# Head pairs with both token tiles in the second attention, earlier turns in the last attention, and routing weights turned two chunks sooner

## The chip, the cores and the metric

The kernel runs on all 8 cores of one Trainium2 chip. Each pair of cores takes one of four batch elements; the two cores of a pair compute the same hidden states for all 256 tokens through the layers up to the last attention, and there each keeps its own 128 tokens as queries. No data goes between cores. The metric is the device time in microseconds (us) of the slowest of the eight cores. PE is TensorE, PEld its weight loads, DVE VectorE, ACT ScalarE, POOL GpSimd, SP SyncE, which issues the DMAs.

## The reference, cut to what matters

Eight layers follow one another, each on the normed output of those before, added to it. The change touches moe1, attn2, moe2 and attn3.

```python
x = x + _L0_xattn_ref(...)     # fp8 product with the context
x = x + _L0_ffn_ref(...)       # ternary FFN
x = x + _L1_xattn_ref(...)     # "attn1"
x = x + _L1_ffn_ref(...)       # "moe1": 8 experts of 176, top 2
x = x + _L2_xattn_ref(...)     # "attn2", below
x = x + _L2_ffn_ref(...)       # "moe2": 32 experts of 96, top 8 with a threshold
x = x + _L3_xattn_ref(...)     # "moe3": expert by token id, weights are the context
x = x + _L3_ffn_ref(...)       # "attn3" (16 causal heads of 16) and "moe4" (4 of 512, top 2)

# attn2: 16 heads; the query products are folded with the key's, so a head's query has 64 + 64 rows
scores = (einsum('bhqd,bkhd->bhqk', q_nope, k_nope) + einsum('bhqr,bkr->bhqk', q_rope, k_rope)) * scale
attn = softmax(where(good, scores, NEG))          # good depends on the token, not on the head
out = einsum('bhqk,bkhd->bqhd', attn, v).reshape(b, lq, H * HD) @ W_o

# moe1, moe2: y = sum over experts of  cw[t, e] * (silu(x Wg_e) * (x Wu_e)) Wd_e
# attn3: attn = softmax(where(causal, q k^T * scale, -inf)); x = residual + (attn v) Wo^T
```

## The kernel before, in words

Every engine has its own instruction stream, written out by hand, and semaphores order them. An engine works its stream in order: a wait holds up all that stands behind it. The layers run one after the other. Between two layers DVE works out the norm's statistics, POOL the inverse root, DVE the normed `xn`, PE turns it; meanwhile PE issues products of zeros (`idle_products`, bf16, 128x512), whose results nobody reads.

**A mixture of experts (moe1, moe2).** The hidden width is cut into chunks of 128 rows (11 in moe1, 24 in moe2). `gate_up(c)` is 12 PE products in fp32r (high and low parts of weights and activations, line 1104), for gate and up; it needs the low part of the weights, which POOL subtracts (`low_gate`, line 489; `low_down`, line 495) after ACT has rounded the high part (`high_gate`, `high_down`). ACT takes Silu of the gate and copies the up part, DVE multiplies both by the routing weight, `down(c)` is 6 products into bank 7 (line 1118). DVE computes the routing weights from the router's logits, with `cw_ready` as the last step (line 1694). They must then be turned (`turn_cw` on PE, line 931), copied by ACT (`turn_back_cw`, line 617), and spread over the partitions by a product with a 0/1 matrix (`spread_cw`, line 943), before DVE can make the first hidden values. PE runs `LEAD` chunks of `gate_up` ahead of `down` (4 in moe1, 6 in moe2), then `turn_cw`, then three `spread_cw`. ACT does `turn_back_cw` ahead of the Silu of chunk `LEAD`.

**attn2.** The queries of the 16 heads are made in 8 head pairs for all 256 tokens (two tiles of 128). A pair passes through: PE products into a bank (`fill2`, kinds "own" and "rope"); DVE reads the own part times cosine (line 1840) and the rope part times sine (`read_rope`, line 1827); POOL (for pairs 0 and 1 DVE, `rotate`, line 1849) adds the two (line 545); ACT rounds the high part (`query_hi`, line 763), POOL (pairs 0 and 1: DVE, `query_lo`, line 1853) subtracts the low part (line 550), which counts up `q2_split`. Four pair slots are in use at a time. Eight steps i (`QUADS`) then handle four heads' worth of score rows each: 12 score products on PE (line 1197), DVE adds the mask and takes the maximum of each (`masked`, line 1814, four instructions), ACT takes four exponentials (line 790), DVE multiplies by the reciprocal sum into `E` (line 1883, `attn2_p_ready`), PE turns `E` (line 1215), ACT and DVE move it, PE forms the outputs (line 1230) and, one step later, their product with `Bo` (line 1241). Score banks alternate, so scores of step i wait for line 1883 of step i - 2. In the kernel before, step i takes token tile `i % 2` and the two head pairs `2 * (i // 2)` and the next. `FILLS` says which later fills PE issues in which step; DVE reads the fills of a step after that step's `masked` and line 1883.

**attn3.** Four steps of four heads. ACT's exponentials go to `E`, PE turns them (`turn_exps3`, line 1305), DVE and ACT move the turned values to `ET` (`move_turned3`, lines 1954 and 857), PE forms the outputs (`outputs3`, line 1332), DVE multiplies by the reciprocal sums, which PE has spread (`spread_sums3`, line 1316; `move_scale3`, line 1961; `outputs3` on DVE, line 1968), and PE projects (`project3`, line 1339). There are two `ET` buffers and, for steps 0 to 2, one pair of banks to turn into. When the last projection is done, the norm of moe4 begins.

Of the kernel before, what the change touches and what calls it, by code (L numbers as in the profile page):

```python
# [128 lines left out]
FILLS = {0: (("own", 4, 4), ("own", 5, 5)), 1: (("rope", 2, 7),), 2: (("own", 6, 7),), 3: (("own", 7, 7),), 4: (("rope", 3, 7),)}  # L129
FIRST_FILLS = (("own", 0, 4), ("rope", 0, 7), ("own", 1, 5), ("own", 2, 2), ("own", 3, 3), ("rope", 1, 6))  # L130
# [35 lines left out]
def build(nc, a, out):  # L166
    ctx = ExitStack()
    with ctx:
# [66 lines left out]
        oT = [big([P, 8, P]) for _ in range(NT)]  # L235
# [24 lines left out]
        o3T, scale3 = ([small([P, P]) for _ in range(2)] for _ in range(2))  # L260
# [217 lines left out]
        def _(pool):  # L478
# [95 lines left out]
        def _(act):  # L574
# [208 lines left out]
            for i in range(QUADS + 3):  # L783
# [69 lines left out]
            def move_turned3(p):  # L853
                act.wait_ge(sem("attn_e_turned"), QUADS + p + 1)
                if p >= 2:
                    act.wait_ge(sem("attn_o_done"), QUADS + p - 1)
                A.copy(ET[p % 2][:, 4:8, :].rearrange("p j t -> p (j t)"), ps[:, turned_bank3(p) + 1, :]
# [33 lines left out]
        def _(pe):  # L891
# [9 lines left out]

            def idle_products(name):

                bank, n = IDLE[name]
                for _ in range(n):
                    pe.matmul(ps[:, bank, :], ident16[:, :], zero16[:, :], start=True, stop=True)  # L906
# [179 lines left out]
            def moe_matmuls(name):  # L1086
# [1044 lines left out]
```

## Time and profile before

| what | us |
| --- | --- |
| median of 3 runs (lowest, highest) | 315.04 (314.01, 315.32) |
| the profiled execution's own time | 314.17 |
| its span on the slowest core (core 5) | 312.4 |
| spans of the eight cores | 308.1 to 312.4 |
| PE / DVE / ACT / POOL busy, core 5 | 267.6 / 190.0 / 173.6 / 146.4 |
| moe1, first `gate_up` to last `down` | about 56 to 85 |
| attn2, first score product to last | 96.5 to 136.8 |
| moe2, first `gate_up` | 154.9 |
| attn3, last projection | 265.1 |

The span runs from the first to the last instruction; the execution's own time holds some 1.8 us more around it. The granted clock is the share of full TensorE speed that the throttle let through, so 1.00 is 2.4 GHz and 0.50 is 1.2 GHz.

### The profile page before, as it was taken

What the parts mean: (1) busy time and instruction counts of PE and PEld (TensorE: products, weight loads), DVE (VectorE), ACT (ScalarE), POOL (GpSimd) and SP (SyncE); (2) the same over time, 40 slices, a digit from 0 to 9 for tenths busy, and PEclk for the clock granted to TensorE, in tenths of its full rate; (3) what the DMA queues carried; (4) which work ended last, traced back from release to release, by engine and by line L of the source; (5) the groups of instructions that cost most, each with busy time, mean ns of one, the idle gap of its engine ahead of it and who ended that gap; (6) DMA issues with size and microseconds to landing.
All of it is one profiled execution on the core that took longest, in us unless ns stands there. A gap on an engine that the chain in (4) does not pass through costs nothing. (4 is left out here: it accounts for less than half of the span.)

```text
span 312.4 us, 5231 instructions; the slowest of 8 cores (308.1 to 312.4 us)
## 1 busy us (share of the span) xinstructions
PE 267.6 (86%) x1808; PEld 214.6 (69%) x1808; DVE 190.0 (61%) x513; ACT 173.6 (56%) x420; POOL 146.4 (47%) x141
## 2 busy tenths in 40 slices
PE   1078899879987789999887999998998887899996
PEld 0034655869955677866586999996785755588885
DVE  4777777977649768583555856557566674541121
ACT  1588656746214646665694666660653871466641
POOL 2000004579305532604177888972555700099960
PEclk9998999999999789999999999999999999999999
DMA  6999930176570000000127465448209200888300
GB/s 185 240 280 331 305 136 1 52 195 201 118 261 2 0 0 2 3 0 2 50 65 211 130 178 178 117 123 252 84 8 301 98 1 2 222 285 285 118 0 19
DMA packets 14061, 39.37 MB, mean 126 GB/s; under 512 B 2715, under 2 KB 4763, under 8 KB 13819
## 3 DMA queue, kind: packets, MB, share of 16 engines
q1 hardware_dynamic: 14035, 39.04, 41.4%
q8 instruction: 15, 0.25, 0.3%
q14 instruction: 11, 0.09, 0.1%
HBM read 38.90 MB, written 0.13 MB: 125 GB/s over the span
## 5 line engine op out<-in xcount | busy, mean ns | idle before, releaser
L489 POOL TENSOR_TENSOR rounded<-raw,rounded 128x512 fp32r<-128x512 f32 (+1 forms) x43 | 51.1, 1190 | 37.6 <-ACT rounded L583 37.6
L1104 PE MATMUL ps<-x_hi,rounded 128*128 128x256 f32 x312 | 52.3, 290 | 2.0 <-POOL rounded L489 1.5
L1104 PEld LDWEIGHTS ps<-x_hi,rounded 128*128 128x128 f32 x312 | 42.9, 191 | 3.3 <-POOL rounded L489 1.3
L483 POOL TENSOR_TENSOR rstd<-rtmp,neghalf 128x2 f32<-128x2 f32 (+1 forms) x10 | 6.8, 680 | 81.0 <-DVE rtmp L1432 62.3
L1118 PE MATMUL ps<-rounded 128*128 128x256 f32 x258 | 37.2, 285 | 1.4 <-ACT rounded L718 0.7
L1118 PEld LDWEIGHTS ps<-rounded 128*128 128x128 f32 x258 | 33.5, 191 | 2.3 <-issue 1.9
L730 ACT ACTIVATE big<-ps 128x256 f32<-128x256 f32 x43 | 16.6, 387 | 31.3 <-PE ps L1104 31.2
L495 POOL TENSOR_TENSOR rounded<-raw,rounded 128x256 fp32r<-128x256 f32 x43 | 31.8, 740 | 3.1 <-ACT rounded L589 3.1
L1104 PE MATMUL ps<-x_lo,rounded 128*128 128x256 f32 x156 | 31.5, 283 | 0.0
L583 ACT CAST rounded<-raw 128x512 fp32r<-128x512 f32 (+1 forms) x43 | 25.3, 594 | 0.0
L1104 PEld LDWEIGHTS ps<-x_lo,rounded 128*128 128x128 f32 x156 | 24.3, 191 | 0.1
L906 PE MATMUL ps<-zero,ident 128*128 128x512 bf16 x92 | 24.4, 416 | 0.0
L565 POOL TENSOR_TENSOR rounded<-big,rounded 128x1024 fp32r<-128x1024 f32 x10 | 23.5, 2370 | 0.8 <-ACT rounded L826 0.8
L2017 DVE SCALAR_TENSOR_TENSOR small<-ps,cw,small 128x256 f32<-128x256 f32 x16 | 7.7, 484 | 26.2 <-ACT small L879 26.1
L1377 PE MATMUL ps<-rounded,x_hi 128*128 128x512 f32 x64 | 22.2, 431 | 0.1
L1197 PE MATMUL ps<-KT_hi,rounded 128*128 128x256 f32 x64 | 16.1, 330 | 6.3 <-DVE big L1883 4.0
L1783 DVE CAST rounded<-ps 128x512 fp32r<-128x512 f32 (+1 forms) x18 | 12.2, 676 | 13.8 <-PE ps L1118 13.5
L790 ACT ACTIVATE ps<-ps,nmx 128x256 f32<-128x256 f32 x32 | 14.3, 446 | 11.2 <-DVE nmx L1814 11.1
L1777 DVE TENSOR_TENSOR ps<-ps,big 128x512 f32<-128x512 f32 (+1 forms) x18 | 12.2, 678 | 12.5 <-PE ps L943 8.7
L1814 DVE CUSTOM_DVE_ANT_0 ps<-ps,out 128x256 f32<-128x256 f32 x32 | 12.8, 452 | 10.2 <-PE ps L1197 10.1
L1197 PEld LDWEIGHTS ps<-KT_hi,rounded 128*128 128x128 f32 x64 | 12.2, 218 | 8.9 <-DVE big L1883 5.9
L589 ACT CAST rounded<-raw 128x256 fp32r<-128x256 f32 x43 | 18.0, 419 | 0.0
(312 smaller groups left out, 599.5 us busy)
## 6 DMA issues: line engine op xcount, KB each, us to landing
raw<-in_moe_w SPq DMA_DIRECT2D x35, 384.0 KB, 3.8
big<-in_moe_w SPq DMA_DIRECT2D x10, 768.0 KB, 8.5
raw<-in_moe_w SPq DMA_DIRECT2D x6, 768.0 KB, 7.7
big<-in_Wo SPq DMA_DIRECT2D x1, 2048.0 KB, 16.2
raw<-in_moe_w SPq DMA_DIRECT2D x8, 256.0 KB, 2.6
big<-in_WuqT SPq DMA_DIRECT2D x1, 768.0 KB, 10.8
big<-in_w1T SPq DMA_DIRECT2D x1, 704.0 KB, 8.4
big<-in_w3T SPq DMA_DIRECT2D x1, 704.0 KB, 11.3
```

The source lines that it names most:

```text
L489: G.tensor_tensor(gate_lo[n % GATE_SLOTS][:, 0:width], raw[:, n % RAW, 0:width], gate_hi[n % GATE_SLOTS][:, 0:width].bitcast(F32), ALU.sub ...
L495: G.tensor_tensor(down_lo[n % DOWN_SLOTS], raw[:, n % RAW, gate_width(n):chunk_width(n)], down_hi[n % DOWN_SLOTS].bitcast(F32), ALU.subtra ...
L565: G.tensor_tensor(gu4_lo[u % SPLIT4], unit_parts(u)[0], gu4_hi[u % SPLIT4].bitcast(F32), ALU.subtract).then_inc(sem("gu4_split"), 1)
L583: A.copy(gate_hi[n % GATE_SLOTS][:, 0:width], raw[:, n % RAW, 0:width]).then_inc(sem("gate_hi_made"), 1)
L589: A.copy(down_hi[n % DOWN_SLOTS], raw[:, n % RAW, gate_width(n):chunk_width(n)]).then_inc(sem("down_hi_made"), 1)
L730: ins = A.activation(kept_sg[:, c % KEPT, :], ps[:, bank, 0:T], ACT.Silu)
L790: ins = A.activation(score, score, ACT.Exp, bias=nmx[:, i % 2, h:h + 1], scale=-1.0, accum_out=esum[:, i % 2, h:h + 1])
L906: pe.matmul(ps[:, bank, :], ident16[:, :], zero16[:, :], start=True, stop=True)
L1104: ins = pe.matmul(ps[:, c % GU_BANKS, j * T:(j + 1) * T], w[j][:, k, :], v[:, k, :], start=(i == 0), stop=(i == len(passes) - 1))
L1118: ins = pe.matmul(ps[:, 7, t * D:(t + 1) * D], h[i % 2][:, at:at + P], w, start=False, stop=False, skip_group_check=True)
L1197: ins = pe.matmul(o, q[:, (2 * g + h // 2) % 4, h % 2, tt * P:(tt + 1) * P], k[:, :], start=(j == 0), stop=(j == 2))
L1377: ins = pe.matmul(ps[:, u % SLOT_BANKS4, :], v[:, k, 0:P], w[u % SPLIT4][:, k, :], start=(i == 0), stop=(i == len(passes) - 1))
```

## The change

1. **attn2 by head pairs.** Step i takes head pair i with both token tiles, in place of two pairs with one tile. So step 0 needs pair 0 alone, and step i waits for `q2_split >= i + 1`. On DVE the first `masked` comes before `query_lo(1)` and the rope half of pair 3; the own part of pair 5 is read in step 1 and not in step 0 (`FILLS_TO_READ`). POOL's add for pair 2 waits only for that pair's rope half (`rope2_read`). Each `oT` belongs to one step, and the product with `Bo` is two instructions per step as before.
2. **Products of zeros in attn2.** PE issues 4 ahead of the scores of step 1, and 8 ahead of those of step 2.
3. **attn3.** The exponentials of steps 2 and 3 are turned ahead of `outputs3(1)`, into banks 0/1 and 2/3; the turned values of step 3 have a buffer of their own, in `small`. The spread sums of steps 2 and 3 go to banks 4 and 5. DVE's order follows.
4. **moe1 and moe2.** `turn_cw` stands ahead of `gate_up(LEAD - 2)` on PE, and `turn_back_cw` ahead of the Silu of chunk `LEAD - 2` on ACT. `spread_cw` stays where it is.

```diff
...
 FILLS = {0: (("own", 4, 4), ("own", 5, 5)), 1: (("rope", 2, 7),), 2: (("own", 6, 7),), 3: (("own", 7, 7),), 4: (("rope", 3, 7),)}
+FILLS_TO_READ = {**FILLS, 0: FILLS[0][:1], 1: FILLS[0][1:] + FILLS[1]}
...
         ET = [big([P, 8, P]) for _ in range(2)]
-        oT = [big([P, 8, P]) for _ in range(NT)]
+        oT = [big([P, NT, P]) for _ in range(QUADS)]
...
         hT4 = [small([P, 2, P], at=10 * 1024 if j == 0 else None) for j in range(2)]
-        o3T, scale3 = ([small([P, P]) for _ in range(2)] for _ in range(2))
+        ET3 = [*ET, ET[0], small([P, 8, P], at=4 * 1024)]
+        o3T, scale3 = ([small([P, P], at=12 * 1024 + (2 * n + j) * 512) for j in range(2)] for n in range(2))
...
         def turned_bank3(p):
-            return 0 if p == QUADS3 - 1 else 4
+            return (4, 4, 0, 2)[p]
         def scale_place3(p):
-            return ps[:, 6, P:2 * P] if p < 2 else ps[:, 2 * (p % 2) + 1, 0:P]
+            return ps[:, 6, P:2 * P] if p < 2 else ps[:, 2 + p, 0:P]
...
             for g in range(1, PAIRS // 2):
-                pool.wait_ge(sem("q_fill_read"), fills_read(next(f for f in ALL_FILLS if f[:2] == ("rope", g))))
                 for hp in (2 * g, 2 * g + 1):
+                    if hp == 2:
+                        pool.wait_ge(sem("rope2_read"), 1)
+                        pool.wait_ge(sem("q2_ready"), 2)
+                    else:
+                        pool.wait_ge(sem("q_fill_read"), fills_read(next(f for f in ALL_FILLS if f[:2] == ("rope", g))))
...
                 pool.wait_ge(sem("q2_ready"), 2 * g + 2)
+                pool.wait_ge(sem("q2_split"), 2 * g)
...
                     n, bank = m["first"] + c, c % GU_BANKS
-                    if c == LEAD[name] and name != "moe3":
+                    if c == LEAD[name] - 2 and name != "moe3":
...
                     if hp >= 4:
-                        act.wait_ge(sem("attn_s_ready"), NT * (hp - 4) // 2 + NT)
+                        act.wait_ge(sem("attn_s_ready"), hp - 3)
...
                 if 0 <= p < QUADS:
-                    g, tt = p // 2, p % 2
                     act.wait_ge(sem("attn_o_done"), p + 1)
-                    A.copy(oT[tt][:, 2 * g:2 * g + 2, :].rearrange("p j t -> p (j t)"), ps[:, 6, tt * T:(tt + 1) * T]
+                    A.copy(oT[p].rearrange("p j t -> p (j t)"), ps[:, 6, p % 2 * T:(p % 2 + 1) * T]
...
                     for c in range(1, LEAD[name]):
+                        if c == LEAD[name] - 2:
+                            turn_cw(name)
                         gate_up(c)
-                    turn_cw(name)
...
                 if i < QUADS:
-                    tt, g = i % 2, i // 2
...
                         pe.wait_ge(sem("q_own_saved"), len(ACT_FILLS))
+                    if i == 2:
+                        pe.wait_ge(sem("q_fill_read"), fills_read(("rope", 1, 6)))
+                        zero_products(6, 8)
...
                         pe.wait_ge(sem("attn2_p_ready"), i - 1)
+                    if i == 1:
+                        pe.wait_ge(sem("q_fill_read"), fills_read(("rope", 0, 7)))
+                        zero_products(7, 4)
+                    pe.wait_ge(sem("q2_split"), i + 1)
                     for h in range(4):
-                        o = head_scores(i, h)
-                        if tt == 0 and h % 2 == 0:
-                            pe.wait_ge(sem("q2_split"), 2 * g + h // 2 + 1)
+                        o, tt = head_scores(i, h), h // 2
                         for j, (q, k) in enumerate(((q_hi, KT_hi), (q_hi, KT_lo), (q_lo, KT_hi))):
-                            ins = pe.matmul(o, q[:, (2 * g + h // 2) % 4, h % 2, tt * P:(tt + 1) * P], k[:, :],
+                            ins = pe.matmul(o, q[:, i % 4, h % 2, tt * P:(tt + 1) * P], k[:, :],
...
                     if i >= Y_FROM and p < QUADS:
-                        tt = p % 2
                         pe.wait_ge(sem("attn2_oT_ready"), p + 1)
-                        for k in (p // 2 * 2, p // 2 * 2 + 1):
-                            ins = pe.matmul(ps[:, 7, tt * D:(tt + 1) * D], oT[tt][:, k, :], Bo[:, k, :], start=False,
+                        for tt in range(NT):
+                            ins = pe.matmul(ps[:, 7, tt * D:(tt + 1) * D], oT[p][:, tt, :], Bo[:, p, :], start=False,
...
                     pe.wait_ge(sem("attn3_v_moved"), 1)
-                elif turned_bank3(p) == 0:
-                    pe.wait_ge(sem("attn3_scale_moved"), p)
-                else:
+                elif p == 1:
...
                     pe.wait_ge(sem("attn3_k_moved"), QUADS3)
-                if p == 1:
+                elif p == 1:
                     pe.wait_ge(sem("attn3_oT_ready"), 1)
+                else:
+                    pe.wait_ge(sem("attn3_et_dve"), 2)
...
             spread_sums3(1)
+            turn_exps3(2)
+            turn_exps3(3)
...
             spread_sums3(2)
-            turn_exps3(2)
+            spread_sums3(3)
             project3(1)
-            turn_exps3(3)
-            spread_sums3(3)
...
             dve.wait_ge(sem("q_filled"), ALL_FILLS.index(rope1) + 1)
-            read_rope(1, rope1[2], (2,))
-            query_lo(1)
-            read_rope(1, rope1[2], (3,)).then_inc(sem("q_fill_read"), 1)
+            read_rope(1, rope1[2], (2,), 2).then_inc(sem("rope2_read"), 1)
...
                     dve.wait_ge(sem("attn_s_ready"), i + 1)
-                    masked(i, out01[:, i % 2, :], SCALE2)
+                    masked(i, lambda h: out01[:, h // 2, :], SCALE2)
...
                                     ).then_inc(sem("attn2_p_ready"), 1)
-                for f in FILLS.get(i, ()):
+                if i == 0:
+                    query_lo(1)
+                    read_rope(1, rope1[2], (3,)).then_inc(sem("q_fill_read"), 1)
+                for f in FILLS_TO_READ.get(i, ()):
...
             outputs3(0)
-            move_scale3(1)
...
             sums3(2)
+            move_scale3(1)
+            move_turned3(2)
+            sums3(3)
+            move_turned3(3)
...
             move_scale3(2)
-            move_turned3(2)
-            sums3(3)
             move_scale3(3)
-            move_turned3(3)
...
```

`zero_products(bank, n)` is the loop of `idle_products` with its bank and count as arguments. Left out above are the `ET3[p]` in place of `ET[p % 2]` in the moves and outputs of attn3, the mask as a function of the head, and renamed variables.

## Rows read from the trace of the kernel before

**Rows 1.** Cores view: span and mean granted clock of single cores.

```profile
core 0: 311.6 us, clock 0.973
core 1: 308.1 us, clock 1.000
...
core 5: 312.4 us, clock 0.984
```

**Rows 2.** Timeline, core 5, start of moe1: start us, us, engine, line, [idle before <-releaser].

```profile
58.48 0.17 DVE L1694 TENSOR_TENSOR cw_parts<-ps,cw_parts 128x16 bf16<-128x16 f32 x1
...
60.95 0.74 PE L1104 MATMUL ps<-x_hi,rounded 128*128 128x256 f32 x4 [0.54 <-POOL rounded L489]
...
62.49 0.28 PE L931 MATMUL ps<-ident,cw_parts 128*128 128x128 bf16 x2
...
64.48 0.83 PE L943 MATMUL ps<-cwT,owner 128*128 128x256 bf16 x6 [1.71 <-ACT cwT L617]
```

**Rows 3.** Timeline, core 5, start of moe2.

```profile
160.43 0.22 DVE L1694 TENSOR_TENSOR cw_parts<-ps,cw_parts 128x64 bf16<-128x64 f32 x1
...
165.22 0.28 PE L931 MATMUL ps<-ident,cw_parts 128*128 128x128 bf16 x2
...
167.22 0.83 PE L943 MATMUL ps<-cwT,absorbed 128*128 128x256 bf16 x6 [1.71 <-ACT cwT L617]
```

**Rows 4.** Windows view, core 5, inside moe2: busy of each engine, PE clock, DMA.

```profile
180.00:190.00 10.00, 10.00 (x86) 9.89 (x85) 6.25 (x10) 6.79 (x19) 8.79 (x10) 1.00 0.60 183
```

**Rows 5.** Timelines, core 1, start of attn2: PE, then DVE, then POOL.

```profile
94.91 0.35 PE L1197 MATMUL ps<-KT_hi,rounded 128*128 128x256 f32 x1
...
98.19 0.39 PE L1197 MATMUL ps<-KT_hi,rounded 128*128 128x256 f32 x1 [2.33 <-DVE rounded L1853]
...
96.49 0.88 DVE L1827 TENSOR_TENSOR big<-ps,qsin 64x256 f32<-64x256 f32 x2
...
99.32 0.43 DVE L1814 CUSTOM_DVE_ANT_0 ps<-ps,out 128x256 f32<-128x256 f32 x1 [0.28 <-PE ps L1197]
...
102.37 0.43 DVE L1814 CUSTOM_DVE_ANT_0 ps<-ps,out 128x256 f32<-128x256 f32 x1 [0.20 <-PE ps L1197]
...
104.07 1.22 DVE L1883 TENSOR_TENSOR big<-ps,ersum 128x1024 f32<-128x1024 f32 x1
105.33 1.78 DVE L1827 TENSOR_TENSOR big<-ps,qsin 64x256 f32<-64x256 f32 x4
107.32 0.43 DVE L1814 CUSTOM_DVE_ANT_0 ps<-ps,out 128x256 f32<-128x256 f32 x1 [0.21 <-PE ps L1197]
...
99.18 2.50 POOL L545 TENSOR_TENSOR big<-big 64x512 f32<-64x512 f32 x2 [1.60 <-DVE big L1827]
```

**Rows 6.** Windows view, core 5, two stretches of attn2.

```profile
102.60:105.30 2.70, 2.70 (x14) 2.52 (x14) 1.22 (x2) 2.68 (x10) 0.73 (x2) 0.59 0.00 0
108.50:111.60 3.10, 3.09 (x13) 3.06 (x14) 1.69 (x5) 0.63 (x4) 1.18 (x1) 0.50 0.00 0
```

**Rows 7.** Score products (line 1197) on cores 0, 1 and 5: durations ns min/median/max, first and last start us.

```profile
L1197 PE MATMUL ps<-KT_hi,rounded x64: 277/283/472, 96.3 to 134.1; 128*128 128x256 f32 x64
...
L1197 PE MATMUL ps<-KT_hi,rounded x64: 278/283/472, 94.9 to 132.6; 128*128 128x256 f32 x64
...
L1197 PE MATMUL ps<-KT_hi,rounded x64: 274/283/775, 96.5 to 136.8; 128*128 128x256 f32 x64
```

**Rows 8.** Timeline, core 5, TensorE in attn3.

```profile
256.46 0.42 PE L1316 MATMUL ps<-ident,rs 128*32 128x128 f32 x8
...
258.52 0.67 PE L1332 MATMUL ps<-big 128*32 128x128 f32 x16 [1.63 <-DVE big L1954]
...
260.27 0.60 PE L1339 MATMUL ps<-big,small 128*128 128x256 f32 x2
...
261.91 0.66 PE L1332 MATMUL ps<-big 128*32 128x128 f32 x16
...
265.09 0.70 PE L1339 MATMUL ps<-big,small 128*128 128x256 f32 x2 [0.50 <-DVE small L1968]
```

More of the change, by code:

```diff
@@ L854, in move_turned3 @@
                 act.wait_ge(sem("attn_e_turned"), QUADS + p + 1)
-                if p >= 2:
+                if p == 2:
                     act.wait_ge(sem("attn_o_done"), QUADS + p - 1)
-                A.copy(ET[p % 2][:, 4:8, :].rearrange("p j t -> p (j t)"), ps[:, turned_bank3(p) + 1, :]
+                A.copy(ET3[p][:, 4:8, :].rearrange("p j t -> p (j t)"), ps[:, turned_bank3(p) + 1, :]
                        ).then_inc(sem("attn_et_act"), 1)
@@ L900, in turn_xn, with zero_products, idle_products @@
                             ins.then_inc(sem("xn_turned"), 1)
-            def idle_products(name):
-                bank, n = IDLE[name]
+            def zero_products(bank, n):
                 for _ in range(n):
                     pe.matmul(ps[:, bank, :], ident16[:, :], zero16[:, :], start=True, stop=True)
+            def idle_products(name):
+                zero_products(*IDLE[name])
             def residual_first(stream, tiles):
@@ L1219, in _ @@
                 if 0 <= p < QUADS:
-                    tt = p % 2
+                    half = p % 2
                     pe.wait_ge(sem("attn_et_act"), p + 1)
@@ L1225, in _ @@
                         pe.wait_ge(sem("attn2_oT_ready"), p)
-                    turned = ET[tt].rearrange("p (h c) t -> p h c t", c=KD)
+                    turned = ET[half].rearrange("p (h c) t -> p h c t", c=KD)
                     for e in range(2):
-                        o = ps[e * KVC:(e + 1) * KVC, 6, tt * T:(tt + 1) * T].rearrange("p (j t) -> p j t", t=P)
+                        o = ps[e * KVC:(e + 1) * KVC, 6, half * T:(half + 1) * T].rearrange("p (j t) -> p j t", t=P)
                         for c in range(KD):
@@ L1237, in _ @@
                     if i >= Y_FROM and p < QUADS:
-                        tt = p % 2
                         pe.wait_ge(sem("attn2_oT_ready"), p + 1)
-                        for k in (p // 2 * 2, p // 2 * 2 + 1):
-                            ins = pe.matmul(ps[:, 7, tt * D:(tt + 1) * D], oT[tt][:, k, :], Bo[:, k, :], start=False,
+                        for tt in range(NT):
+                            ins = pe.matmul(ps[:, 7, tt * D:(tt + 1) * D], oT[p][:, tt, :], Bo[:, p, :], start=False,
                                             stop=False, skip_group_check=True)
@@ L1331, in outputs3 @@
                     for c in range(KD):
-                        ins = pe.matmul(ps[h * HP3:(h + 1) * HP3, 6, 0:P], v3[:, c, head3(p, h), :], ET[p % 2][:, h * KD + c, :],
+                        ins = pe.matmul(ps[h * HP3:(h + 1) * HP3, 6, 0:P], v3[:, c, head3(p, h), :], ET3[p][:, h * KD + c, :],
                                         start=(c == 0), stop=(c == KD - 1))
@@ L1813, in masked @@
                     score = head_scores(i, h)
-                    ins = V.tensor_tensor_reduce(out=score, in0=score, in1=left_out, scale=-scale, scalar=-3.0 * NEG, op0=ALU.add,
+                    ins = V.tensor_tensor_reduce(out=score, in0=score, in1=left_out(h), scale=-scale, scalar=-3.0 * NEG, op0=ALU.add,
                                                  op1=ALU.min, accum_out=nmx[:, i % 2, h:h + 1])
@@ L1819, in masked, with read_rope @@
                 ins.then_inc(sem("attn_max_ready"), 1)
-            def read_rope(j, bank, hps):
+            def read_rope(j, bank, hps, last=None):
+                last = 2 * j + 1 if last is None else last
                 for hp in hps:
@@ L1828, in read_rope @@
                                               qsin[rows, :], ALU.mult)
-                        if (hp, h) != (2 * j + 1, 1):
+                        if (hp, h) != (last, 1):
                             ch.do(ins)
@@ L1941, in row_max3 @@
                 dve.wait_ge(sem("attn_s_ready"), QUADS + i + 1)
-                masked(i, causal01[:, :], SCALE3)
+                masked(i, lambda h: causal01[:, :], SCALE3)
             def sums3(p):
@@ L1950, in move_turned3 @@
                 dve.wait_ge(sem("attn_e_turned"), QUADS + p + 1)
-                if p >= 2:
+                if p == 2:
                     dve.wait_ge(sem("attn_o_done"), QUADS + p - 1)
                 banks = slice(turned_bank3(p), turned_bank3(p) + (1 if p in ACT_TURNED3 else 2))
-                V.tensor_copy(ET[p % 2][:, 0:4 * (banks.stop - banks.start), :].rearrange("p j t -> p (j t)"),
+                V.tensor_copy(ET3[p][:, 0:4 * (banks.stop - banks.start), :].rearrange("p j t -> p (j t)"),
                               ps[:, banks, :].rearrange("p a n -> p (a n)")).then_inc(sem("attn3_et_dve"), 1)
```

## The prediction

> **What bounds the kernel now.** I read the cores view first, then TensorE's busy time by stage in the windows view, then the timeline of each stage the change touches, and the chain that ended last. The cores differ: the fastest, core 1, spans 308.1 us at a granted clock of 1.000, the slowest, core 5, 312.4 at 0.984, and core 0 311.6 at 0.973 [rows 1]. The slowest core is the metric, so I follow all three. Inside a mixture of experts PE is busy 10.00 of 10.00 us and POOL 8.79 [rows 4]: PE is the bound there, and what is taken off PE's idle time at the start of the stage comes off the end. In attn2 no engine is full; a loop of PE's scores, DVE's masks and DVE's multiplication sets the pace. In attn3 it is a chain of short steps that passes between PE, DVE and ACT. The change works on idle time at the start of moe1 and moe2, at the start of attn2, and in the second half of attn3.
>
> **Routing weights, moe1 and moe2.** PE turns the weights after the whole lead and then idles 1.71 us until ACT has copied them [rows 2, 3]; ACT stands behind the Silu, copies and rounding of the last lead chunks. In moe1 the turning starts at 62.49 and the spreading at 64.48; in moe2 at 165.22 and 167.22. The weights were ready at 58.65 and 160.65. In the new order PE turns them two chunks sooner. A chunk of `gate_up` is 1.4 to 1.5 us, and so the new places are about 58.8 and 161.3, both behind the weights, by 0.15 and 0.6 us. Should DVE be that much late, all of the remaining lead on PE waits behind `turn_cw`, but PE then idles for POOL anyway (0.54 us ahead of the chunk at 60.95 [rows 2]), which hides both such a delay and the 0.28 us of turning. ACT's copy (0.4 us) moves ahead of one Silu; POOL's low parts are made from raw data rounded earlier and do not wait for it yet. The spreading then begins where the turning began: 64.48 - 62.49 = 2.0 us, and 167.22 - 165.22 = 2.0 us. DVE's first hidden values must follow: in moe1 DVE builds the mask of attn2 until about 63.2, the weights are spread at about 62.9, and three passes of 0.7 us bring the high part at 65.4, while PE spreads, adds the residual and runs a chunk until 65.8. So nothing is late. What could take some back is POOL, which is 88% busy [rows 4]; bounds for each stage are 1.5 (POOL's wait of 0.54 comes a second time) and 2.0. I take 2.0 twice: **4.0 us**.
>
> **attn2 by head pairs, the undisturbed case.** On core 1, step 0's scores start at 94.91, PE then waits 2.33 us for pair 1's low part, goes on at 98.19, and `masked(0)` starts at 99.32; `masked(1)` at 102.37, `masked(2)` at 107.32 [rows 5]. New order, from the same 94.91: twelve score products at 0.12 us each and 0.2 us to DVE give 96.5. DVE is in the rope half of pair 2 until 97.4 [rows 5], so `masked(0)` starts at 97.4 (1.9 sooner) and ends at 99.0. Then DVE does the low part of pair 1 (0.7), the rope half of pair 3 (0.9) and the own part of pair 4 (0.7), until 101.3. Scores 1 wait for that low part, 99.7, and are with DVE at 101.4: `masked(1)` is 0.9 sooner. `masked(1)` to the start of line 1883 takes 104.07 - 102.37 = 1.7 and line 1883 takes 1.22 [rows 5]: 104.4. Now DVE has both the own part of pair 5 (0.7, moved here) and the rope half of pairs 4 and 5 (1.78) before `masked(2)`: 106.9, where it was 107.32, so 0.4 of the lead is left; scores 2, released at 104.4, would be there by 106.1. So DVE has become what is late. `masked(2)` to scores 3 and the later steps keep their pace of about 4.8 us, since they hold the same instructions. The fill of own 6 on PE waits for that rope read, and the turning of step 0 stands behind it, but not scores 3. I take **0.5 us**, bounds 0 (the moved read costs all) and 1.0 (`masked(1)`'s lead stays).
>
> **Does the supply of pairs hold?** POOL's two adds take 2.50 us, 1.25 each [rows 5]. Pair 2 is added from 97.6, pair 3 after DVE's read, 100.6 to 101.9, ACT rounds in between, and the low part of pair 2 is there at 103.2, against 104.4 where scores 2 want it. Slack 1.2 us; for pair 4 I get 1.3 by the same steps, for pair 6 0.4, hidden by PE, which is full in step 5. DVE's low part of pair 1 starts within 0.1 us of the end of POOL's add.
> The Trainium skill (SBUF — State Buffer, section "SBUF: two separate sides") says that a DVE instruction with two SBUF inputs and a GpSimd instruction reading SBUF lock each other out for the whole instruction. By that, `query_lo(1)` could stand up to one add late, and the 0.5 would be gone, which is the lower bound above; no row here shows a DVE instruction held for a whole POOL instruction.
>
> **The clock in attn2.** Core 5 has the same instructions as core 1, but its granted clock was 0.59 and 0.50 in two stretches, that is partly and wholly at 1.2 GHz, after PE had idled [rows 6]. From first to last score product core 5 took 136.8 - 96.5 = 40.3 us, core 0 134.1 - 96.3 = 37.8, core 1 132.6 - 94.9 = 37.7 [rows 7]; core 5 paid 2.6. The new order takes away the idle 2.33 us, and 4 products of zeros (about 0.9 us at 0.22 each) fill the wait ahead of scores 1, 8 (1.8) the one ahead of scores 2. On core 1's times the fills of step 0 end at 98.3, the four at 99.2, before 99.7; the rope fill ends at about 102.3, the eight at 104.1, before 104.4. Both are hidden, at nothing, by 0.5 and 0.3 us. At 1.2 GHz they cost twice, 1.8 and 3.5, and the cover is gone: with fills and scores also doubled, scores 2 come up to 5 us later, a loss of about 1 against core 5 now. I take the upper level held: **2.6 more on core 5, nothing on cores 0 and 1**. The bounds are -1 and 2.6.
>
> **attn3.** After spreading the sums of step 1 at 256.46, PE waits until 258.52 for DVE's double move of step 1 [rows 8]. Now PE turns step 2 at 256.85 and step 3 at 257.8 (about 1.0 each; the exponentials of step 3 end at 257.5), outputs 1 follow at 258.8, 0.3 later than now, the two spreads (0.4 each) at 259.2 and 259.6, projection 1 at 260.0. DVE moves step 2 at 258.0 and step 3 at 259.0, then makes outputs 1 ready at 259.95 and moves the scale of step 2 by 260.25. Outputs 2 start at 260.4, where they were at 261.91 [rows 8]. From there to projection 3 it was 265.09 - 261.91 = 3.2; 0.25 of it was DVE's move of step 3 in the way, which is done by then, so 2.95: 263.35. **1.7 us**, bounds 1.0 and 2.0. moe4's norm follows at once, and its weights' queue is released by the same outputs, so it moves too; the change adds no DMA.
>
> **The sum.** Common: 4.0 + 0.5 + 1.7 = 6.2. Core 5: 312.4 - 6.2 - 2.6 = 303.6. Core 1: 301.9. Core 0: 311.6 - 6.2 = 305.4, which becomes the slowest, as its clock was lost elsewhere. The span falls 312.4 - 305.4 = 7.0, and the profiled execution's own time of 314.17 becomes 307.2. The median of the runs was 0.87 above that execution, so I forecast 315.04 - 7.0 = **308.0**; the likeliest case alone spans 306.5 to 309.5.
>
> **The rivals.**
> (a) The clock falls in attn2 all the same, and reaches the products of zeros. For it: core 5 lost it there, and so did others. Against: the longest idle stretch is gone. Core 5 then gains 6.2 or, at the bound, 5.2: 308.9 to 309.9. Chance 0.17.
> (b) The turning two chunks sooner is not worth it, since POOL, not ACT, then holds PE: up to 4.0 is lost, 312.0. Against: POOL's later low parts lead PE by over 1 us. 0.05.
> (c) attn3's gain is lost in DVE's new order, where two moves come ahead of outputs 1: 309.7. 0.07.
> (d) The slower side: pairs are wanted one per step, and DVE, POOL, ACT and POOL again pass them on. If each low part came later than line 1883 of two steps before, every step from 2 to 7 would wait. To eat 7.0 and 1.6 more it must be 1.4 us in each of six steps, beyond the slack of 0.4 to 1.3; then some 317. POOL is free half the time in attn2, which speaks against it. 0.04.
> (e) More than the sum, because less idle also keeps the clock at the starts of moe1 and moe2: 306.0 or less, 0.09.
> The forecast holds 0.58. The range 305.5 to 310.5 takes in the forecast, (a), (c) and most of (e). A measurement of this kernel can tell about 0.5% (1.6 us) from no change. Faster by more than that are all but (d) and some of (b): 0.93; same 0.03; slower 0.04.
>
> **What would show it.** `spread_cw` right behind the last lead chunk, with no idle for line 617; `masked(0)` 2.5 us after the first score product and `masked(2)` 12.0 after it, on all cores; clock 1.00 in attn2; first to last score product near 37 on every core; turnings of steps 2 and 3 of attn3 side by side and 1.7 less from 256.46 to the last projection. Wrong would be: a wait of PE for POOL's line 550 in attn2, products of zeros at double length ahead of scores 2, or POOL's line 489 ahead of `gate_up` after the spreading.

## The result, and the profile after

The changed kernel took 0.9671 of the time of the kernel before, 95% interval 0.9588 to 0.9754. On 315.04 us that is 304.7 us, with 302.1 to 307.3 for the interval. The three executions that were compared took 304.69, 304.72 and 306.11 us; they are few, as executions in which one half of the chip was disturbed are left out of every comparison of times here (the stages of experiment 7 are read from such an execution, ahead of the 271 us at which its disturbance begins). A later comparison of the same kernel, with five executions, gave 0.9711 (0.9677 to 0.9745), or 305.9 us. The forecast was 308.0 with a range from 305.5: the sign is right, the gain is larger than forecast, and the time of the first comparison lies 0.8 us below the range. That of the later one lies 0.4 inside it, but 2.1 below the forecast.

The cores view of the changed kernel's profiled execution (span, mean granted clock), which took 306.11 us where 307.2 was forecast, and then TensorE's row of the page:

```profile
core 0: 302.5 us, clock 0.994
core 1: 302.8 us, clock 0.994
core 2: 304.3 us, clock 0.989
core 3: 302.2 us, clock 1.000
core 4: 301.9 us, clock 0.994
core 5: 302.7 us, clock 0.989
core 6: 302.9 us, clock 0.994
core 7: 304.2 us, clock 0.994
```

```profile
PE 270.7 (89%) x1820; PEld 215.9 (71%) x1820; DVE 189.8 (62%) x513; ACT 173.6 (57%) x420; POOL 146.5 (48%) x141
```

The 12 more TensorE instructions than the 1808 before are the zero products. The fastest core went from 308.1 [rows 1] to 301.9, which is 6.2 less: the forecast's common part to the tenth. That the two spans agree so closely is in part luck, since core 4 lost some clock before attn1 and core 1 had lost none before; the lengths of the stages below add up to the same 6.2 (2.0 + 2.0 + 0.6 + 1.6). The slowest went from 312.4 to 304.3, which is 8.1 less. The spread between cores went from 4.3 to 2.4. So the two parts of the forecast have to be judged apart: what the instructions do in the new order, and what the clock does on some of the cores.

**Routing.** The timeline of core 2 at the start of moe1 (start us, us, engine, line, idle before and its releaser), TensorE and then VectorE:

```profile
59.01 0.40 PE L1113 MATMUL ps<-x_lo,rounded 128*128 128x256 f32 x2
59.25 0.28 PE L940 MATMUL ps<-ident,cw_parts 128*128 128x128 bf16 x2
59.34 0.72 PE L1113 MATMUL ps<-x_hi,rounded 128*128 128x256 f32 x4
...
61.38 0.74 PE L1113 MATMUL ps<-x_hi,rounded 128*128 128x256 f32 x4 [0.36 <-POOL rounded L491]
...
62.92 0.83 PE L952 MATMUL ps<-cwT,owner 128*128 128x256 bf16 x6
...
58.90 0.17 DVE L1707 TENSOR_TENSOR cw_parts<-ps,cw_parts 128x16 bf16<-128x16 f32 x1
```

The weights were ready at 59.07 and turned at 59.25, with no idle time. The spreading follows the last lead chunk without the 1.71 us of [rows 2], and POOL's wait has gone down from 0.54 to 0.36, since the turning took place ahead of it. From the first `gate_up` product to the first spreading product it was 8.62 us on every core and is 6.63 on every core. In moe2 12.35 became 10.36, on the cores that kept their clock there; core 0 before and cores 2, 5 and 7 after show 0.4 to 0.6 more. That is 2.0 and 2.0.

**attn2.** Its start on core 1, TensorE and then VectorE, to be laid beside [rows 5]:

```profile
93.72 0.36 PE L1211 MATMUL ps<-KT_hi,rounded 128*128 128x256 f32 x1
...
96.94 1.03 PE L911 MATMUL ps<-zero,ident 128*128 128x512 bf16 x4
98.51 0.39 PE L1211 MATMUL ps<-KT_hi,rounded 128*128 128x256 f32 x1 [0.54 <-DVE rounded L1868]
...
100.91 1.89 PE L911 MATMUL ps<-zero,ident 128*128 128x512 bf16 x8
103.22 0.39 PE L1211 MATMUL ps<-KT_hi,rounded 128*128 128x256 f32 x1 [0.42 <-DVE big L1896]
...
96.21 0.43 DVE L1828 CUSTOM_DVE_ANT_0 ps<-ps,out 128x256 f32<-128x256 f32 x1
...
100.24 0.43 DVE L1828 CUSTOM_DVE_ANT_0 ps<-ps,out 128x256 f32<-128x256 f32 x1 [0.16 <-PE ps L1211]
...
103.79 1.78 DVE L1842 TENSOR_TENSOR big<-ps,qsin 64x256 f32<-64x256 f32 x4
105.61 0.43 DVE L1828 CUSTOM_DVE_ANT_0 ps<-ps,out 128x256 f32<-128x256 f32 x1
```

`masked(0)`, `masked(1)` and `masked(2)` start 2.5, 6.5 and 11.9 us after the first score product; the forecast's steps gave 2.5, 6.5 and 12.0. The 2.33 us of idle time is 0.54, and both groups of zero products end before what they cover. The score products of cores 1 and 5 (durations in ns, first and last start) answer to [rows 7]:

```profile
L1211 PE MATMUL ps<-KT_hi,rounded x64: 277/283/469, 93.7 to 130.8; 128*128 128x256 f32 x64
```

```profile
L1211 PE MATMUL ps<-KT_hi,rounded x64: 274/283/466, 93.2 to 130.3; 128*128 128x256 f32 x64
```

Both take 37.1, and so do the other six. The longest product has fallen from 775 ns to 466 on core 5: none ran at the lower clock.

**attn3.** Core 2, TensorE, to be laid beside [rows 8]:

```profile
249.99 0.42 PE L1329 MATMUL ps<-ident,rs 128*32 128x128 f32 x8
250.34 1.97 PE L1316 MATMUL ps<-ident,big 128*128 128x128 f32 x16
252.24 0.66 PE L1345 MATMUL ps<-big 128*32 128x128 f32 x16
252.70 0.64 PE L1329 MATMUL ps<-ident,rs 128*32 128x128 f32 x16
253.41 0.70 PE L1352 MATMUL ps<-big,small 128*128 128x256 f32 x2
254.04 0.67 PE L1345 MATMUL ps<-big 128*32 128x128 f32 x16
...
257.00 0.70 PE L1352 MATMUL ps<-big,small 128*128 128x256 f32 x2 [0.50 <-DVE small L1984]
```

From the spreading of step 1 to the last projection it was 265.09 - 256.46 = 8.63 [rows 8] and is 257.00 - 249.99 = 7.01: 1.6 less.

### The profile page after: what moved, and what is told of

Its sections match the earlier page's. It is cut to its first block, busy times and chain, and to the rows that moved or that the text cites. A ratio compares the mean times of both kernels' runs of the same rounds, so it can differ in the third digit from the quotient of the medians.

```text
span 304.3 us, 5257 instructions; the slowest of 8 cores (301.9 to 304.3 us)
## 1 busy us (share of the span) xinstructions
PE 270.7 (89%) x1820; PEld 215.9 (71%) x1820; DVE 189.8 (62%) x513; ACT 173.6 (57%) x420; POOL 146.5 (48%) x141
## 4 chain that ended last, share of the span: by engine, by line
PE 63%; DVE 17%; ACT 6%; issue 5%; DMA 3%; POOL 3%; SPq 1%; DVEq 0%
PE ps L1113 15%; PE ps L1127 8%; PE ps L1390 7%; PE ps L1406 5%; DMA big<-in_w3T 3%; PE ps L1211 3%; PE ps L1254 2%; DVE ps L1828 2%; PE ps L911 2%; PE ps L1244 2%; PE ps L922 2%; PE ps L952 1%; PE ps L1281 1%; POOL rstd L485 1%; DVE xn L1459 1%
## 5 line engine op out<-in xcount | busy, mean ns | idle before, releaser
L1113 PE MATMUL ps<-x_hi,rounded 128*128 128x256 f32 x312 | 53.4, 294 | 1.1 <-ACT x_hi L619 0.6
L1113 PEld LDWEIGHTS ps<-x_hi,rounded 128*128 128x128 f32 x312 | 44.1, 196 | 2.0 <-DVE x_hi L1480 0.8
L1127 PE MATMUL ps<-rounded 128*128 128x256 f32 x258 | 37.2, 285 | 1.4 <-ACT rounded L725 0.7
L911 PE MATMUL ps<-zero,ident 128*128 128x512 bf16 x104 | 27.8, 417 | 0.0
L911 PEld LDWEIGHTS ps<-zero,ident 128*128 128x128 bf16 x104 | 10.7, 108 | 13.1 <-issue 4.5
L572 POOL TENSOR_TENSOR rounded<-raw,rounded 128x1024 fp32r<-128x1024 f32 x6 | 14.4, 2416 | 6.2 <-ACT rounded L832 6.2
```

What stands on the lines that cost most here:

```text
L572: G.tensor_tensor(gu4_lo[u % SPLIT4], unit_parts(u)[0], gu4_hi[u % SPLIT4].bitcast(F32), ALU.subtract).then_inc(sem("gu4_split"), 1)
L1113: ins = pe.matmul(ps[:, c % GU_BANKS, j * T:(j + 1) * T], w[j][:, k, :], v[:, k, :], start=(i == 0), stop=(i == len(passes) - 1))
L1127: ins = pe.matmul(ps[:, 7, t * D:(t + 1) * D], h[i % 2][:, at:at + P], w, start=False, stop=False, skip_group_check=True)
```

## The experiments

Two measures are used. The first is the length of a stage on each core, read from the timelines: it says what an edit does to the schedule, and where a core lost clock. The second is the time, as a share of that of the kernel before, beside the mean over the compared executions of the slowest core's span: before it is 313.3 (16 executions; 313.2 to 313.8 in the later sets, of 10 to 15), after 303.4 (3) and in the repeat 304.6 (5), together 304.15, so 9.15 less. With 6.2 of it from the schedule, 3 us are to be explained.

The length given for moe1 runs from the first spreading product to the start of the last 30 `down` products, which stand in one row. It is 17.0 us on a core that lost nothing there. Before, it was 18.5 or 18.6 on cores 0, 3 and 6; after, 17.0 on all eight. The rows of the kernel before, core 0's first and last, then core 5's last (its first is in [rows 2]):

```profile
62.70 0.83 PE L943 MATMUL ps<-cwT,owner 128*128 128x256 bf16 x6 [1.71 <-ACT cwT L617]
...
81.27 3.93 PE L1118 MATMUL ps<-rounded 128*128 128x256 f32 x30
```

```profile
81.47 3.92 PE L1118 MATMUL ps<-rounded 128*128 128x256 f32 x30
```

Core 0 took 81.27 - 62.70 = 18.57 and core 5 81.47 - 64.48 = 16.99, both behind the same wait of 1.71.

**1. Routing undone in the changed kernel**

```
-                    if c == LEAD[name] - 2 and name != "moe3":
+                    if c == LEAD[name] and name != "moe3":
...
-                        if c == LEAD[name] - 2:
-                            turn_cw(name)
                         gate_up(c)
+                    turn_cw(name)
```

> The changed kernel with the turning of the routing weights put back to where it was, in moe1 and moe2. The two waits of 1.7 us for the copy come back: 2.0 us for each stage on every core, so from about 304.9 to 308.9 by the schedule alone. Theory A (those waits also let TensorE's clock fall now and then, in the stretch behind them): some cores show moe1 from first spreading to last down above 17.0 us and moe2 above 67.2, the slowest core pays 1.5 more, and the time is 310 to 311. Theory B (the extra gain of the changed kernel is chance, which cores fell in which execution): 308.9, and moe1 and moe2 at 17.0 and 67.2 on as many cores as in the changed kernel.

Measured: 0.9861 (0.9825 to 0.9897); slowest core 309.1, 4.9 above 304.15, where the schedule alone is 4.0. The waits are back (8.61 and 12.35), and moe1 took 18.5 us again, on cores 0, 2 and 3. That is theory A.

**2. Routing alone in the kernel before**, the same edit the other way.

> The kernel before with the routing weights turned two chunks sooner and nothing else. Schedule alone: 4.0 us less, 311.0. Theory A (the waits also cost clock): moe1 17.0 and moe2 67.2 on all eight cores, slowest core 1 to 2 us less again, 309 to 310. Theory B (chance): 311.0, with one to three cores above 17.0 in moe1.

Measured: 0.9835 (0.980 to 0.987); slowest core 308.1, 5.2 less than before, so 1.2 beyond the schedule. moe1 17.0 on all cores. In attn2, first to last score product took 37.7 or 37.8 on three cores, 39.1 or 39.2 on three and 40.4 on two, so the clock fell there as it did before the change.

**3. The routing waits filled with zero products in the kernel before, nothing moved**

```
                     turn_cw(name)
+                    for _ in range(7):
+                        pe.matmul(ps[:, 4, :], ident16[:, :], zero16[:, :], start=True, stop=True)
```

> The kernel before with 7 products of zeros (1.5 us) behind the turning of the weights in moe1 and moe2, in the 1.7 us in which TensorE waits for the copy. The schedule stays as it is. Theory A (idle there lets the clock fall): moe1 at 17.0 and moe2 at 67.2 on all cores, first spreading unmoved at 8.6 and 12.35 after the first gate_up, and 1 to 2 us off the time, 313 to 314. Theory B (chance): same time as before, 315, and one to three cores still above 17.0.

Measured: 0.9995 (0.9965 to 1.0025), slowest core 313.1, so the gain expected of theory A did not come in the time. moe1 took 17.0 on every core, so the clock's loss there is gone, but attn2 still took 39.1 to 40.4 on six cores, and one such core sets the end. The windows of core 0 (us, then busy us and instructions of PE, weight loads, DVE, ACT, POOL, then the granted clock, DMA) of experiments 1 and 3, around the wait (60 to 62.5) and behind it:

```profile
60.00:62.50 2.50, 1.13 (x11) 0.91 (x9) 1.54 (x2) 2.34 (x8) 2.50 (x4) 1.00 0.48 154
...
64.50:68.00 3.50, 3.50 (x17) 3.32 (x16) 3.36 (x6) 0.00 (x0) 1.49 (x2) 0.51 0.64 159
```

```profile
60.00:62.50 2.50, 2.45 (x17) 1.53 (x16) 1.55 (x2) 2.33 (x8) 2.50 (x4) 1.00 0.50 154
...
64.50:68.00 3.50, 3.50 (x29) 3.45 (x28) 3.36 (x6) 1.47 (x4) 1.75 (x3) 1.00 0.63 175
```

The stages begin within 0.02 us of each other on the two cores. PE was busy for 1.13 us of the 2.50 in one and for 2.45 in the other; behind it the clock is 0.51, that is 1.2 GHz for nearly all of the stretch, against 1.00, and the 3.5 us hold 17 products against 29. This is the loss of 1.5 us, and the wait of 1.7 us is what it follows. One such pair proves little, as 20 of 32 cores kept their clock behind the unfilled wait; the counts over all profiles, given with the step that failed, carry it.

**4. attn2's part alone**: the kernel before with the head pairs, the new places of DVE's reads and the zero products.

> The kernel before with the change of the second attention alone, its 12 products of zeros too. First to last score product 37.1 us on all cores, where it was 37.7 to 40.4. By the predicted sum the slowest core is one that lost its clock elsewhere, so 0.6 to 1.5 us less: 313.5 to 314.5. If most of the 3 us that the forecast missed lay here, 311.5 to 312.5.

Measured: 0.9898 (0.9869 to 0.9927), 3.2 us, the second of the two cases that were expected; slowest core 310.25, 3.1 less. attn2 took 37.1 on all cores. moe1 took 18.5 or more on cores 1, 2 and 6. As the schedule's part is 0.6, the clock in attn2 is worth 2.5 to the slowest core.

**5. The zero products of attn2 taken out of the changed kernel**

```
-                        zero_products(6, 8)
...
-                        zero_products(7, 4)
```

> The changed kernel without the 4 and the 8 products of zeros in the second attention. If they are hidden, as predicted, and only hold the clock: first to last score product stays 37.1 us on the cores that keep the clock, and the others show 38 to 40; the time rises from 304.9 to 306 or 307. Rival: the new order alone has taken the idle away, the products do nothing, 37.1 on all cores and the time the same. Second rival: they are on the path, and the time falls by up to 1 us without them.

Measured: 0.9726 (0.9665 to 0.9787), slowest core 304.6, as in the repeat of the changed kernel. Seven cores took 37.1 or 37.2; core 4 took 37.9, and its window beside that of core 5:

```profile
100.00:105.00 5.00, 2.80 (x13) 2.65 (x13) 4.53 (x13) 2.36 (x9) 2.50 (x3) 0.72 0.00 0
```

```profile
100.00:105.00 5.00, 2.10 (x15) 1.60 (x14) 4.81 (x14) 2.50 (x9) 2.50 (x3) 1.00 0.00 0
```

So the new order does nearly all of it without them. But it does so with nearly as much idle time left. TensorE on core 5:

```profile
97.79 0.35 PE L1209 MATMUL ps<-KT_hi,rounded 128*128 128x256 f32 x1 [1.48 <-DVE rounded L1866]
...
102.53 0.35 PE L1209 MATMUL ps<-KT_hi,rounded 128*128 128x256 f32 x1 [2.20 <-POOL rounded L557]
```

In the old order the two waits were 2.33 and 2.15 us (core 1 before); here they are 1.48 and 2.20. The second ended with DVE's line 1894, which was done at 102.43; the POOL instruction named in the row ended just after it, but the low part that these scores need was done at 101.2. Why the clock held on seven cores all the same is not shown. The zero products guard against a smaller fall, of 0.7 us, seen here on one core.

**6. The old order of attn2 with zero products in its two waits**: nine before the second half of step 0's scores, eight before those of step 2.

> The kernel before with products of zeros in the waits of the second attention, old order of the steps: 9 ahead of the second half of scores 0, and 8 ahead of scores 2. If attention's share of the missing gain is the clock: 37.7 us from first to last score product on all eight cores, where it was 37.7 to 40.4, and 2 to 3 us off the time, 312.5 to 313.5, nearly what the new order gives. If it is the new order itself: 315, unchanged.

Measured: 0.9969 (0.9938 to 1.0001), slowest core 312.3, 0.9 less and not the 2 to 3 expected. attn2 took 37.7 on all eight cores, so the falls are gone there and the old schedule's length is bare: the 0.6 to 37.1 is what the new order is worth by itself. moe1 took 18.5 on cores 3, 4 and 7.

**7. All the waits of 3 and 6 filled in the kernel before**: not one instruction of the computation moved.

> The kernel before with both sets of waits filled: the 7 products of zeros behind the turning in moe1 and moe2, and the 17 of the second attention. No instruction of the computation is moved. Filling the moe waits alone gave no time, as attention's falls hid it; if the two losses of clock add up in the slowest core, filling both takes 3 to 4 us off, 311.5 to 312.5. If only attention's counts, the same as with attention's alone.

Measured: 0.9897 (0.9849 to 0.9945), slowest core 309.9 (3 executions), so 3.3 us less, as expected. By the intervals it is 1.7 to 4.8 less, where 3 alone is between 0.8 more and 1.1 less, and 6 alone 0 to 2.0 less. All cores took 17.0 in moe1 and 37.7 in attn2. Experiment 3 alone gave 0.2 and 6 alone 0.9 by the slowest core: each leaves the other stage's losses, and the time is that of the worst core. In the mean of the eight spans, where one core's loss does not hide another's, the three are worth 0.6, 0.9 and 2.3, which comes nearer to adding up.

**8. attn3 undone in the changed kernel**

```
-            turn_exps3(2)
-            turn_exps3(3)
...
-            spread_sums3(3)
+            turn_exps3(2)
...
+            turn_exps3(3)
+            spread_sums3(3)
```

with VectorE's order and the tiles as before.

> The changed kernel with the last attention as before. From first query product to last projection 24.2 us where the changed kernel has 22.6, on every core, so 1.6 us more: 306.5. If its clock fell there too, more; the traces so far show no such core.

Measured: 0.9783 (0.9745 to 0.9822), slowest core 306.4, 2.2 above 304.15. From the first query product to the last projection 24.2 us again, against 22.6; the schedule accounts for 1.6, and the rest is within the intervals.

**9. The changed kernel again**, no edit.

> The changed kernel as it is, once more, beside the two below and for a closer ratio. The marks of its trace are expected as in its first profile: moe1 17.0 and attention 37.1 us on all cores. If the extra gain is the clock's, as the filled waits suggest, the time is again 304.5 to 305.5; if it was chance, nearer the forecast's 308.0.

Measured: 0.9711 (0.9677 to 0.9745), executions of 305.0 to 307.3, so somewhat above the 304.5 to 305.5 that were expected and below 308.0. Its stages have the same lengths as in the first profile; the falls that are left are at the start of moe2 (0.42 us on cores 0, 1 and 4) and before attn1.

**10. The own part of pair 5 read before `masked(1)` again**

```
-FILLS_TO_READ = {**FILLS, 0: FILLS[0][:1], 1: FILLS[0][1:] + FILLS[1]}
+FILLS_TO_READ = FILLS
```

> The changed kernel with the own part of pair 5 read in step 0 of the second attention, as before, and not in step 1. The forecast said that VectorE's total work up to the third masked() sets its start, so that the place of the read does not matter: 37.1 us from first to last score product, and the same time. If the place matters, up to 0.7 us either way.

Measured: 0.9696 (0.966 to 0.9732); attn2 took 36.9 on all cores, 0.2 less. VectorE on core 1 around `masked(1)`:

```profile
98.35 0.43 DVE L1828 CUSTOM_DVE_ANT_0 ps<-ps,out 128x256 f32<-128x256 f32 x1
...
101.54 1.29 DVE L1855 TENSOR_TENSOR big<-ps,qcos 128x512 f32<-128x512 f32 x2
102.75 0.42 DVE L1828 CUSTOM_DVE_ANT_0 ps<-ps,out 128x256 f32<-128x256 f32 x1
...
107.57 0.43 DVE L1828 CUSTOM_DVE_ANT_0 ps<-ps,out 128x256 f32<-128x256 f32 x1
```

`masked(1)` is 4.40 us after `masked(0)` instead of 4.03, so it is later by 0.4; but `masked(2)`, at 107.57, comes 9.22 after `masked(0)` instead of 9.40, and the stage is shorter: what stood ahead of `masked(2)` was the tighter place. The difference in the time is within the intervals.

**11. Three zero products more at the start of moe2**, two of them between the turning of `xn` and the router's products.

```
-IDLE = {... "moe2": (3, 11), ...}
+IDLE = {... "moe2": (3, 12), ...}
...
+            zero_products(3, 2)
```

> The changed kernel with three more products of zeros at the start of moe2, one ahead of the turning of xn and two between it and the router, where TensorE waits 0.3 and 0.5 us. Theory A (short idle stretches at a stage's start let the clock fall): first spreading 10.35 us after the first gate_up on all cores, where the changed kernel has 10.8 to 10.9 on three of them, and 0 to 0.5 us off the slowest core. Rival: the falls at that place stem from the second attention's tail and stay, on two to four cores.

Measured: 0.9692 (0.9661 to 0.9722). From the first `gate_up` product of moe2 to the spreading 10.35 on all eight cores, where the changed kernel had 10.8 or more on three. Windows of core 0 in the repeat (9) and in this run:

```profile
149.00:151.00 2.00, 2.00 (x11) 2.00 (x11) 1.57 (x10) 1.54 (x2) 0.00 (x0) 0.50 0.00 0
151.00:153.00 2.00, 2.00 (x14) 2.00 (x13) 1.73 (x12) 1.47 (x4) 0.71 (x1) 0.65 0.03 8
```

```profile
149.00:151.00 2.00, 2.00 (x19) 2.00 (x18) 1.75 (x10) 1.99 (x4) 0.00 (x0) 1.00 0.03 8
151.00:153.00 2.00, 1.67 (x14) 1.47 (x14) 1.76 (x12) 2.00 (x6) 1.47 (x2) 1.00 0.00 0
```

The fall is gone; the time can't be told from that of experiment 9.

**12. Edits 10 and 11 together, and the early idle stretches filled as well**: four more zero products ahead of `turn_hq(0)`, three behind ScalarE's first Silu of the dense layer, before its hidden values are waited for.

> The changed kernel with pair 5's own part read in step 0, the three products of zeros at the start of moe2, and 7 more in the first feed-forward layer: 3 ahead of the first query products, where TensorE waits 0.8 us, and 4 more ahead of the first turning, where it waits 0.95. If the rest of the cores' spread is clock lost between 20 and 50 us, the granted clock there is 1.00 on all cores, the marks are 36.9, 10.35 and 17.0, and the time is 0.5 to 1.5 us under the changed kernel's, 304 to 305. Rival: what spreads the cores there is the landing of the first loads, and the time is that of the changed kernel less the 0.2 us of the second attention.

Measured: 0.9643 (0.961 to 0.9676), four executions of 304.2 to 305.2, the slowest core 302.8 on average. The windows view from 30 to 35 us shows core 0 of the changed kernel and then core 1 of this one:

```profile
30.00:35.00 5.00, 4.78 (x36) 3.77 (x37) 3.98 (x17) 3.30 (x4) 0.00 (x0) 0.66 0.93 285
```

```profile
30.00:35.00 5.00, 4.37 (x40) 3.18 (x41) 4.33 (x13) 3.37 (x5) 0.00 (x0) 1.00 0.81 259
```

No core's clock fell between 29 and 40 us, where it had fallen on five cores in the changed kernel and on three in its repeat; on two cores it still fell at 22. Six of the eight cores have a mean clock of 1.000, the others 0.994, and the lengths of moe1, attn2, moe2 and attn3 are as short as any seen, on every core. It beats the kernel before by 3.6%. Against the changed kernel it is 0.7% by experiment 9, with intervals that just part, and 0.3% by the first comparison, with intervals that overlap. Which of its edits brings it was not separated.

## Why the prediction was right and where it went wrong

**Routing, 4.0: right.** Measured 2.0 and 2.0. That POOL's wait hides the turning, and that DVE's first hidden values are there in time, held as put.

**attn2 undisturbed, 0.5: right**, measured 0.6 (37.7 to 37.1). The three masks stand within 0.1 us of their forecast places. Left out was that the moved read of own 5 could be placed better: experiment 10 shows 0.2 us.

**Supply of pairs and the SBUF rule: the supply held.** `query_lo(1)` started at 97.77 on core 1, where `masked(0)` ended, and no score product waited for POOL's low part: pair 2's was done at 102.07, 1.1 us ahead of scores 2, where the forecast had 1.2. Rival (d) is out. By the Trainium skill (SBUF — State Buffer, section "SBUF: two separate sides") `query_lo(1)` could have stood up to one add late, but POOL's add had ended at 97.73, so that was not put to the test; `masked(1)` came at 6.5 us as worked out without it. Elsewhere on that core, VectorE's addition of two SBUF operands (L1864 at 94.33, below) met two multiplications of GpSimd that read SBUF. It began inside the first, which ended at 94.72, took 0.94 us where another took 0.69, and ended 0.55 behind it; the second, begun at 94.67, took 1.72 where the first took 1.51. These times agree with the page, by which each would be held until the other's instruction had ended; from the rows alone, both could as well have run side by side and slower.

```profile
91.25 0.69 DVE L1864 TENSOR_TENSOR big<-big 64x512 f32<-64x512 f32 x1
...
94.33 0.94 DVE L1864 TENSOR_TENSOR big<-big 64x512 f32<-64x512 f32 x1
...
93.21 1.51 POOL L540 TENSOR_TENSOR big<-big,qcos 64x512 f32<-64x512 f32 x1 [8.50 <-ACT big L788]
...
94.67 1.72 POOL L540 TENSOR_TENSOR big<-big,qcos 64x512 f32<-64x512 f32 x1
```

**The clock in attn2: right in size.** Core 5 went from 40.3 to 37.1, 2.6 of it clock. Rival (a) did not happen on any core. Of the two reasons that the forecast gave, the zero products have a small share in the new order (experiment 5), while in the old order they are enough by themselves (experiment 6). The other reason, that the longest idle stretch is gone, holds only with them: without them a wait of 2.20 us is left. What it is in the new order that then keeps the clock stays open.

**attn3, 1.7: right** but for 0.1. Rival (c) is out: experiment 8 gives the part back at 1.6 in the schedule. So is rival (b), by experiments 1 and 2.

**The step that failed** is "Core 0: 311.6 - 6.2 = 305.4, which becomes the slowest, as its clock was lost elsewhere". Core 0 had lost 3.5 us against core 1 [rows 1], and the lengths of its stages say where: 1.6 in moe1 behind the spreading, 0.4 at the start of moe2 and 1.6 in moe2 behind its spreading (together 3.6; core 0 had begun moe1 0.2 sooner than core 1 and lost 0.1 in attn2). The first and the last stand right behind the two waits of 1.7 us that the change removes. The forecast read these waits on core 5 alone [rows 2, 3], which happened to keep its clock there, and took "elsewhere" for "where the change does nothing". The same 1.71 us wait stood on all cores; in moe1 the clock fell behind it on 12 of the 32 cores of the four profiles that have it unfilled (before, 1, 4, 6), and on none of the 80 of the ten profiles in which it is gone or filled. In moe2 it fell behind the wait on 3 of the 32 alone, each of which had also lost clock at the stage's start; with the wait gone or filled, 17 cores lost clock at that start and none of them behind it.

So the clock term was 0.8 (7.0 - 6.2) and measured 3.0 (9.15 - 6.2). Experiment 7 gives it by itself: 3.3, with the schedule as it was. In the mean of the eight spans it gives 2.3, and the changed kernel's repeat is 8.5 less than the kernel before by that mean, again 2.3 more than 6.2. 6.2 and 3.3 make 9.5, beside 9.15 from the slowest cores, 9.1 from the ratio of experiment 9 and 10.4 from the first.

This is rival (e), in its direction and its mechanism, except that the clock is kept behind the spreading and not where moe2 begins, where the changed kernel still loses it on three cores. It had 0.09 and "306.0 or less". The rows of core 0's clock in moe1 and moe2 were in the trace and would have turned the chances round. Worked from them, with no falls left behind the waits that go, the slowest core is core 1's 301.9 plus what is still lost before attn1 and at the start of moe2; that measured 1.5 and 2.7 (303.4 and 304.6).

The Trainium skill (TensorE: Matmul & The Clock Gate, section "What's actually happening") says that the throttled state is the default and that activity releases it. The rows agree as far as they go: the windows shown have 1.00 or about 0.5, or a value between where they hold both levels, and the falls looked at followed idle time or thin work of PE. That idle time of this length need not bring one is shown by the cores that kept their clock.

**Still open:** what decides which cores fall behind the same wait (cores 0, 3, 6, then 0, 2, 3, then 1, 2, 6, then 3, 4, 7), and whether experiments 10 and 11 each bring anything to the time. Neither was settled by the runs. On the first, the traces say this much: whichever core it was, the fall in moe1 began 1.2 to 1.9 us behind the end of the wait, on all 12.

## What to carry to other kernels

On a kernel whose time is that of its slowest core, read the granted clock and the length of each stage on all cores before you price an idle stretch: in moe1 a wait of 1.7 us cost its own length on every core and 1.5 us more on three of eight, behind it. By the slowest core such losses need not add up part by part, since another core's loss elsewhere can cover the one removed: two edits worth 0.2 and 0.9 us alone were worth 3.3 together. The mean over the cores is the better measure of a part. Where the wait can't be taken away, zero products in it kept the clock behind it here, on all cores, and cost nothing, as they ended before what they cover (the first spreading stayed at 8.62 us in experiment 3).

## What the runs showed of the hardware that was not expected

- An idle stretch of 1.7 us of PE within dense work was enough for the clock to fall from 2.4 to 1.2 GHz on some cores. It fell after the wait was over, on products that stood close together: the window 64.50 to 68.00 of experiment 1 is wholly busy at 0.51.
- The same instructions at the same places ran at the lower clock on three cores and not on five, and on other cores in each profile.
- In the new order of attn2 without zero products, PE is busy for no more than 2.10 of the 5.00 us from 100 us on core 5 (experiment 5), with a wait of 2.20 us in it, and still the clock stayed at 1.00 there; seven of eight cores lost nothing.
- Ten zero products more, at three places, left no core of the profile below a mean clock of 0.994 (0.989 in the changed kernel). Fastest and slowest core were 1.5 us apart on average over its four executions, and 2.5 over the eight of the changed kernel.
